# Eight-core graph kernel, head attention: where the mask of a score tile is written into its PSUM bank

## The diff under test

Of the 32 score tiles of a pair 14 no longer get their mask by an identity product in pairs 0 to 2: ScalarE copies `noedge_t` into the bank (j = 3 in every step, j = 1 in the first six), one exponential after the one that freed the bank. The score product is then added onto the copy. In the last pair VectorE makes 20 such copies (three in steps 0, 1, 6 and 7, two in the others), the tiles rotate over five banks, and the reciprocal of the sums of pair 2 is cut into four, one behind the copies of each of steps 2 to 5. VectorE begins the copies of the last pair after the sums of pair 1. The order on TensorE is now tiles 0 and 1, row, tile 2, row, tile 3, context, row, and `project` moves from step 6 to step 7 of the last pair.

```diff
+def mask_by(n):
+    hp, kt, j = n // (4 * T), n // 4 % T, n % 4
+    if n < 3 or j == 0:
+        return PE_MASK
+    if hp == PAIRS - 1:
+        return PE_MASK if kt in DIVIDING and j == 2 else DVE_MASK
+    return ACT_MASK if j == 3 or (j == 1 and kt < T - 2) else PE_MASK
+DIVIDING = range(2, T - 2)
+def tile_bank(n):
+    if n < 4 * T * (PAIRS - 1) or n >= 4 * (T * PAIRS - 2):
+        return 4 + n % 3
+    return (4, 5, 6, 1, 3)[n % 5]
...
+            def masks(kt):
+                for n in range(4 * (T * (PAIRS - 1) + kt), 4 * (T * (PAIRS - 1) + kt + 1)):
+                    if mask_by(n) == DVE_MASK:
...
+                        v.tensor_copy(psum[:, tile_bank(n), :], noedge_t[:, kt, halves[n % 2]]).then_inc(S["dve_mask"], 1)
...
-            for use in slot_order[:-2]:
+            for use in slot_order[:-3]:
                 if use[0] == "max":
                     cut_maxima(use[1])
                 empty(use)
+            for kt in range(T):
+                masks(kt)
+                if kt in DIVIDING:
...
+                    last = v.reciprocal(rl[:, c], psum[:, slot_bank(n), c])
...
-                    a.activation(work[:, n % PROBS, :], psum[:, 4 + n % 3, :], ACT.Exp).then_inc(S["prob_ready"], 1)
+                    a.activation(work[:, n % PROBS, :], psum[:, tile_bank(n), :], ACT.Exp).then_inc(S["prob_ready"], 1)
+                    m = AFTER.get(n - 1)
+                    if m is not None and mask_by(m) == ACT_MASK:
+                        act.wait_ge(S["prob_ready"], n)
+                        a.copy(psum[:, tile_bank(m), :], noedge_t[:, m // 4 % T, halves[m % 2]]).then_inc(S["act_mask"], 1)
...
-                    if n >= 3:
-                        pe.wait_ge(S["prob_ready"], n - 2)
-                    mm(psum[:, 4 + n % 3, :], identb_s[:], noedge_t[:, kt, (j % 2) * HALF:(j % 2 + 1) * HALF],
-                       start=True, stop=False)
+                    if mask_by(n) == ACT_MASK:
+                        pe.wait_ge(S["act_mask"], MASK_COUNT[n])
+                    elif mask_by(n) == DVE_MASK:
+                        pe.wait_ge(S["dve_mask"], MASK_COUNT[n])
+                    else:
+                        if n in BEFORE:
+                            pe.wait_ge(S["prob_ready"], BEFORE[n] + 1)
+                        mm(psum[:, bank, :], identb_s[:], noedge_t[:, kt, halves[j % 2]], start=True, stop=False,
+                           skip_group_check=True)
...
                     scores(hp, kt, (0, 1))
                     row()
-                    scores(hp, kt, (2, 3))
+                    scores(hp, kt, (2,))
                     if kt:
                         row()
+                    scores(hp, kt, (3,))
                     if kt:
                         context(hp, kt - 1)
-                    if hp == PAIRS - 1 and kt == T - 2:
+                    if hp == PAIRS - 1 and kt == T - 1:
                         project()
-                    if rest and not rows and kt >= (T - 2 if hp + 1 < PAIRS else 2):
+                    if rest and not rows and kt >= (T - 2 if hp + 1 < PAIRS else 1):
                         fill(rest.pop(0))
                     row()
```

More of the change, by code:

```diff
@@ L36 @@
 TOP_AT = 5
+PE_MASK, ACT_MASK, DVE_MASK = range(3)
+def mask_by(n):
[10 more added lines that the diff above has]
+    return (4, 5, 6, 1, 3)[n % 5]
+TILES = 4 * T * PAIRS
+BEFORE, AFTER = {}, {}
+for _n in range(TILES):
+    for _m in range(_n - 1, -1, -1):
+        if tile_bank(_m) == tile_bank(_n):
+            BEFORE[_n], AFTER[_m] = _m, _n
+            break
+MASK_COUNT = [sum(mask_by(_m) == mask_by(_n) for _m in range(_n + 1)) for _n in range(TILES)]
 NORM_FIRST = 3
@@ L180, in build @@
                  "proj_ready part1_ready rest_ready part2_ready part3_ready rows0_in keys0_in rows_in maxpart_ready maxrow_ready rowmax_done "
-                 "slot_ready slot_free v_psum v_ready score_ready prob_ready pv_done pair_saved "
+                 "slot_ready slot_free act_mask dve_mask v_psum v_ready score_ready prob_ready pv_done pair_saved "
                  "wh_psum wh_ready f2_ready f1_psum f1_ready fcol_saved alone_ready alone_psum alone_saved "
@@ L519, in cut_maxima @@
                 v.tensor_tensor(c[2], rest, c[1], ALU.subtract).then_inc(S["maxpart_ready"], 1)
+            def masks(kt):
+                for n in range(4 * (T * (PAIRS - 1) + kt), 4 * (T * (PAIRS - 1) + kt + 1)):
+                    if mask_by(n) == DVE_MASK:
+                        if n in BEFORE:
+                            dve.wait_ge(S["prob_ready"], BEFORE[n] + 1)
+                        else:
+                            dve.wait_ge(S["slot_free"], slot_at[("row", PAIRS - 1, T - 1, 1)] + 1)
+                        v.tensor_copy(psum[:, tile_bank(n), :], noedge_t[:, kt, halves[n % 2]]).then_inc(S["dve_mask"], 1)
             dve.wait_ge(noedge_t_ready, T)
-            for use in slot_order[:-2]:
+            for use in slot_order[:-3]:
                 if use[0] == "max":
@@ L525, in _ @@
                 empty(use)
+            hp = PAIRS - 2
+            n = slot_at[("sum", hp)]
+            for kt in range(T):
+                masks(kt)
+                if kt in DIVIDING:
+                    i = DIVIDING.index(kt)
+                    c = slice(i * P, (i + 1) * P)
+                    if i == 0:
+                        dve.wait_ge(S["slot_ready"], n + 1)
+                        dve.wait_ge(S["slot_free"], slot_at[("sum", hp - 1)] + 1)
+                    last = v.reciprocal(rl[:, c], psum[:, slot_bank(n), c])
+                    if i == TH - 1:
+                        link(last)
+                        v.tensor_tensor(ctxn[:, hp, :], pvs[:, hp % 2, :], rl[:], ALU.mult).then_inc(S["slot_free"], 1)
+                        dve.wait_ge(S["slot_free"], n + 1)
+                        dve.sem_inc(S["divided"], 1)
             dve.wait_ge(S["slot_free"], slot_at[("row", 0, T - 1, 1)] + 1)
@@ L921, in project @@
                     slots_free(slot_at[use])
+                pe.wait_ge(S["prob_ready"], 4 * (T * PAIRS - 2))
                 pe.wait_ge(S["ctx_in"], 16 * 4 * (PAIRS - 1))
@@ L958, in scores @@
                     n = 4 * (T * hp + kt) + j
-                    if n >= 3:
-                        pe.wait_ge(S["prob_ready"], n - 2)
-                    mm(psum[:, 4 + n % 3, :], identb_s[:], noedge_t[:, kt, (j % 2) * HALF:(j % 2 + 1) * HALF],
-                       start=True, stop=False)
-                    mm(psum[:, 4 + n % 3, :], k_rows[0:ROWS + PARTS, 2 * hp + j // 2, kt * P:(kt + 1) * P],
-                       q_rows[0:ROWS + PARTS, 2 * hp + j // 2, (j % 2) * HALF:(j % 2 + 1) * HALF],
-                       start=False, stop=True).then_inc(S["score_ready"], 1)
+                    bank = tile_bank(n)
+                    if mask_by(n) == ACT_MASK:
+                        pe.wait_ge(S["act_mask"], MASK_COUNT[n])
+                    elif mask_by(n) == DVE_MASK:
+                        pe.wait_ge(S["dve_mask"], MASK_COUNT[n])
+                    else:
+                        if n in BEFORE:
+                            pe.wait_ge(S["prob_ready"], BEFORE[n] + 1)
+                        mm(psum[:, bank, :], identb_s[:], noedge_t[:, kt, halves[j % 2]], start=True, stop=False,
+                           skip_group_check=True)
+                    mm(psum[:, bank, :], k_rows[0:ROWS + PARTS, 2 * hp + j // 2, kt * P:(kt + 1) * P],
+                       q_rows[0:ROWS + PARTS, 2 * hp + j // 2, halves[j % 2]],
+                       start=False, stop=True, skip_group_check=True).then_inc(S["score_ready"], 1)
             def context(hp, kt):
```

## The computation

```
q, k, v = (h @ Wq, h @ Wk, h @ Wv), split in 8 heads of 16
scores = q @ k.T / sqrt(16)
scores = where(adjacency > 0, scores, -1e9)
w = softmax(scores)
ctx = w @ v
x = x + concat(ctx) @ Wo + bo
```

## Baseline

| what | number |
|---|---|
| time of the profiled execution | 339.73 us |
| span of its slowest core (core 3) | 337.8 us |
| TensorE, VectorE, ScalarE busy in the span | 304.5, 214.7, 155.1 us |
| exponentials of the score tiles, line 710 | 128 of 601 ns |
| identity products, line 961, and score products, line 963 | 128 each |
| row maxima on VectorE, line 461 | 64 of 1223 ns |
| copy of 128x512 from PSUM by ScalarE, line 715 | 600 ns |
| copy of 128x512 by VectorE, line 489 | 0.43 us |
| granted TensorE clock from 150 us to 250 us | 1.00 |
| first identity product of pairs 1, 2, 3 | 152.67, 183.50, 215.58 us |
| last `context` product done, ScalarE takes the sums | 241.82 us |

### One profiled run, no edit

One profiled execution on the slowest core, in us unless ns is written; L12 is line 12 of the kernel. 1 busy time (PEld: TensorE's weight loads), 2 busy tenths in 40 slices (PEclk: granted clock), 3 DMA queues, 4 the chain that ended last, 5 costly groups with the idle time before them and its releaser, 6 DMA issues.

```text
span 337.8 us, 4109 instructions; the slowest of 8 cores (333.9 to 337.8 us)
## 1 busy us (share of the span) xinstructions
PE 304.5 (90%) x1461; PEld 135.5 (40%) x1461; DVE 214.7 (64%) x449; ACT 155.1 (46%) x286; POOL 52.3 (15%) x32
## 2 busy tenths in 40 slices
PE   7698999969757499999999899999899999999995
PEld 2343444426411033323332333222464466644564
DVE  2854556367649848826884986432086877768762
ACT  1306334251700035576555655667314778246780
POOL 4106946098200000000000000000032000110000
PEclk9899999996967569999999999999999999999999
DMA  6988030300289500000000000000000000000000
GB/s 177 327 265 243 1 124 0 114 14 0 55 133 122 64 3 0 0 3 0 0 2 2 17 2 0 1 17 16 3 0 0 3 0 0 2 0 0 3 31 31
DMA packets 6099, 14.99 MB, mean 44 GB/s; under 512 B 1456, under 2 KB 1712, under 8 KB 6080
## 3 DMA queue, kind: packets, MB, share of 16 engines
q1 hardware_dynamic: 5984, 14.55, 17.8%
q0 software_dynamic: 96, 0.20, 0.2%
HBM read 10.63 MB, written 0.52 MB: 33 GB/s over the span
## 4 chain that ended last, share of the span: by engine, by line
PE 75%; DVE 10%; ACT 6%; issue 5%; DMA 2%; POOL 1%; SPq 0%; DVEq 0%; ACTq 0%
PE banks L1133 10%; PE banks L974 9%; PE banks L961 8%; PE banks L963 8%; PE banks L905 7%; PE banks L845 6%; PE banks L800 5%; PE banks L1040 3%; PE banks L834 3%; PE banks L1093 2%; PE banks L1043 2%; PE banks L855 2%; PE banks L857 2%; PE banks L856 2%; DVE xn L364 1%
## 5 line engine op out<-in xcount | busy, mean ns | idle before, releaser
L461 DVE CUSTOM_DVE_ANT_0 h_parts<-banks,noedge 128x1024 bf16<-128x1024 f32 x64 | 76.8, 1223 | 21.0 <-PE banks L905 18.6
L710 ACT ACTIVATE work<-banks 128x512 f32<-128x512 f32 x128 | 67.9, 601 | 46.7 <-PE banks L963 46.5
L905 PE MATMUL banks<-k_rows,q_rows 96*128 96x512 bf16 x128 | 43.2, 436 | 9.0 <-DMA k_rows<-kp 5.8
L961 PE MATMUL banks<-noedge_t,identb_s 128*128 128x512 bf16 x128 | 49.0, 383 | 1.1 <-ACT work L710 1.1
L963 PE MATMUL banks<-q_rows,k_rows 99*128 99x512 bf16 x128 | 48.8, 382 | 0.0
L280 POOL TENSOR_TENSOR rstd<-var,minus_half 128x4 f32<-128x4 f32 x8 | 8.1, 1017 | 201.9 <-DVE var L358 201.9
L294 POOL TENSOR_SCALAR noedge_t<-stage 128x1024 bf16<-128x1024 int32 x8 | 29.7, 3715 | 35.0 <-DMA stage<-in_adj_t 34.6
L1133 PE MATMUL banks<-wh,work 128*128 128x129 f32 x256 | 35.0, 285 | 0.0
L974 PE MATMUL banks<-work,vp 128*32 128x512 f32 x256 | 33.8, 605 | 0.0
L1133 PEld LDWEIGHTS banks<-wh,work 128*128 128x128 f32 x256 | 30.4, 191 | 5.3 <-issue 3.6
L565 DVE SCALAR_TENSOR_TENSOR work<-banks,fcol,work 128x512 f32<-128x512 f32 x32 | 23.2, 746 | 10.5 <-PE banks L1040 10.4
(11 more groups left out here) (146 smaller groups left out, 340.1 us busy)
## 6 DMA issues: line engine op xcount, KB each, us to landing
stage<-in_adj SPq DMA_DIRECT2D x8, 512.0 KB, 11.8
stage<-in_adj_t SPq DMA_DIRECT2D x8, 512.0 KB, 5.3
q_rows<-qp SPq DMA_DIRECT2D x6, 192.0 KB, 6.5
k_rows<-kp SPq DMA_DIRECT2D x6, 192.0 KB, 12.4
late_s<-in_late_pack SPq DMA_DIRECT2D x1, 898.0 KB, 15.6
gru_s<-in_gru_pack SPq DMA_DIRECT2D x1, 643.0 KB, 7.5
xs<-in_x SPq DMA_DIRECT2D x1, 512.0 KB, 4.8
out<-stage SPq DMA_DIRECT2D x2, 256.0 KB, 2.1
```

The source lines that it names most:

```text
L461: v.tensor_tensor_reduce(junk[:, n % 2, :], two_banks(bank), noedge[:, t, :], 1.0, LOWEST, ALU.add, ALU.max, rowmax[:, hp, a * T + t:a * T ...
L710: a.activation(work[:, n % PROBS, :], psum[:, 4 + n % 3, :], ACT.Exp).then_inc(S["prob_ready"], 1)
L905: last = mm(psum[:, bank + h, :], q_rows[0:ROWS, 2 * hp + a, t * P:(t + 1) * P], k_rows[0:ROWS, 2 * hp + a, halves[h]], start=True, stop=True)
L961: mm(psum[:, 4 + n % 3, :], identb_s[:], noedge_t[:, kt, (j % 2) * HALF:(j % 2 + 1) * HALF], start=True, stop=False)
```

## Timing with the edit

Run time went up by 3.0%.

The kernel after takes 350.89 us (median of 4 runs, 350.37 to 351.49) against 340.57 us before: ratio 1.0304, 95% interval 1.0283 to 1.0326, 10.3 us more. Some executions show a lower TensorE clock on the cores of a die and are some per cent longer; all times and ratios here are of the others. The profiled execution took 350.37 us, with a span of 348.3 us on its slowest core (core 5).

What follows compares the result with a forecast made beforehand. TensorE was taken to bound the stage; -1.8 + 5.1 + 0.5 - 0.3 = +3.5 us, lowered to +2.4 us, gave 342.7 us, with 338.5 to 344.8 us in 8 of 10 cases.

Steps and rivals of the forecast that it cites:

- The lengths of the steps: Pairs 0 to 2: steps with rows 4.02 for 4.15 us (-1.8 us), without rows 3.58 for 2.84 (+5.1 us).
- The copies: Copies into PSUM, estimated at 0.6 us; shorter ones would take off up to 3 us, so +3.5 became +2.4 us.
- The first steps of the pairs: First steps of pairs, without context: they add about 0.5 us.
- The last pair: VectorE held by pair 1's sums, first context slips to about 222.6 us, later steps shorten; about 0.3 us gained.
- The way to the other side: Copies last only about 0.4 us, last pair gains over 2 us: about 338.5 us; faster by over 0.2%: chance 0.25.

## Looking back

### Why the prediction had the side right and the size wrong

**The measured outcome and its main cause.** A pair of heads goes in eight steps of four score tiles (0 to 3); five or six steps of pairs 0 to 2 also make "rows" of the next pair. The change made the kernel 10.3 us slower (340.57 to 350.89 us), by waits of TensorE in two places. In the seven steps of pairs 0 to 2 that make no rows, ScalarE's copy for tile 3 comes third in its queue, behind two exponentials of the same step, and TensorE has nothing else to do; with those seven copies put back as identity products the kernel took 345.6 us, 4.9 less. At the start of the last pair VectorE, which must now write six masks, is still at the sums of pair 1; with those six masks made by TensorE the last pair shortened by 5.6 us and the kernel by 4.4. With both put back, and the very first copy as well (tile 3 of the first step of pair 0), the kernel took 340.21 us, as before the change (ratio 0.9999, 0.9981 to 1.0018), though 33 of 41 ScalarE copies and 14 of 20 VectorE copies remained.

**The lengths of the steps: right.** The prediction followed one step: the first exponential begins 0.64 us after the step, a bank comes back 0.65 us after an instruction of ScalarE begins, so tile 3's product starts at 2.27 us, a step with rows takes 4.02 us and one without 3.58. Measured: 2.26, 4.02 and 3.58 us. That the place in the queue sets this, and not ScalarE's load, was shown by moving the same copies one exponential earlier: 3.71 and 3.25 us, and 6.1 us off the kernel. Beside rows TensorE has work to do meanwhile, so there the step even shortened, from 4.15 to 4.02 us; without rows it has none.

**The copies: sized rightly, then hedged away.** The prediction's sum was +3.5 us, and 1.1 us were taken off in case copies into PSUM were shorter than the 0.6 us of an exponential. They took 0.602 us on ScalarE and 0.69 us on VectorE. The Trainium skill, "ScalarE: Activation LUTs", section "Step-by-step: what each stage is for", says that ScalarE writes PSUM faster than SBUF. No run here shows that by itself: the copy from SBUF into PSUM took 0.602 us, the exponential from PSUM into SBUF 0.601 us, and one from SBUF to SBUF in a later stage 0.623 us.

**The first steps of the pairs: too small.** The first steps were put at +0.5 us in all, and the second ones counted among those that shorten. On core 5, against the same core before, the first two steps of pairs 0 to 2 took 3.1 us more, on core 3 1.3 us. Two things were left out. In pair 1 the second step grew by 0.5 us (4.15 to 4.65): ScalarE also saves the sums of the pair before there, and the step's first exponential begins right behind that. And in pair 0 TensorE stood 1.70 us for the very first copy, which came behind the load of the exponential's table (1.28 us) and two exponentials:

```profile
122.71 1.28 ACT L770 ACT_TABLE_LOAD   x1 [30.90 <-PE banks L1034]
...
125.63 0.45 PE L1034 MATMUL banks<-q_rows,k_rows 99*128 99x512 bf16 x1 [1.70 <-ACT banks L774]
```

On cores 1 and 5 the clock was then down again (0.66 from 125 to 130 us), and their pair 0 took 33.9 to 34.0 us, where the others took 32.4 to 32.8. With the copies of the steps without rows put back pair 0 took 31.0 us, and with this first copy and the last pair's first six put back too 30.3 us, where on five of six cores a DMA for pair 1 then set its end.

**The last pair: the term that failed.** It was forecast as a gain of 0.3 us, with the first context at 7.0 us after the pair's start and the later steps each shorter by some 0.45 to 0.7 us. It lost 4.3 us (26.23 to 30.52). The wait for VectorE was in the sum, but three things were put at nothing, without a reason given:

- The clock. TensorE stood for 3.48 us and came back at half clock (0.50 from 225 to 230 us; 1.2 GHz in place of 2.4). With products of no use in that wait the clock stayed at 1.00 and the last pair took 1.8 us less. The Trainium skill, "TensorE: Matmul & The Clock Gate", section "What's actually happening", says that half rate is the resting state and activity lifts it; the trace agrees (0.97 while the clock fell, 0.50 after).
- Steps 6 and 7. Only steps 2 to 5 shortened as forecast, to 2.40 us. From step 6 on the tiles rotate over three banks again (`n >= 4 * (T * PAIRS - 2)` in `tile_bank`), so that the copy for tile 3 has to wait for the first exponential of its own step, as ScalarE's copies do in the pairs before; there the prediction followed this wait, here it did not. Step 6 took 3.34 us where about 2.15 were forecast (0.7 less than 2.85): VectorE, which had a product of 0.69 us ahead of its three copies, was ready 0.12 us before that exponential had freed the bank, so its own queue bound it nearly as much. In step 7 TensorE stood 0.99 us for the last copy, and its context began 2.35 us into the step where about 1.2 was forecast (an estimate: 1.84 us before, less three products of 0.22). These rows of the kernel after show it, first of the timeline of both steps, then of the chain of work that ended last, in step 6:

```profile
241.82 2.10 DVE L562 CAST banks<-noedge_t 128x512 f32<-128x512 bf16 x3
...
245.29 0.39 PE L1032 MATMUL banks<-noedge_t,identb_s 128*128 128x512 bf16 x1
...
246.57 0.69 DVE L562 CAST banks<-noedge_t 128x512 f32<-128x512 bf16 x1 [0.84 <-ACT work L770]
...
247.32 0.39 PE L1034 MATMUL banks<-q_rows,k_rows 99*128 99x512 bf16 x1 [0.99 <-DVE banks L562]
247.64 1.06 PE L1045 MATMUL banks<-work,vp 128*32 128x512 f32 x8
```

```profile
242.59 0.61 ACT work L770
243.22 0.71 DVE banks L562
243.98 0.39 PE banks L1034
```

- The start itself, at full clock, was 0.4 us later than forecast (7.37 us in the run with products in the wait).

1.8 + 2.4 + 0.4 us is the 4.6 us between forecast and measured. Of the three the clock was tested by a run; no run put back the copies of steps 6 and 7, whose share is read from the rows. Against the sum of +3.5 us the rest is in pairs 0 to 2 outside the seven steps: forecast at -1.3 us (-1.8 and +0.5), measured at +0.7.

**The way to the other side.** The prediction let the kernel get faster, to 338.5 us, if copies took only about 0.4 us. None did: on ScalarE they took 0.592 to 0.619 us, on VectorE no less than 0.61 us each.

**The account.** Seven steps at 0.74 us: +5.2. The late start of the last pair: +5.6, of which 1.8 is the clock and 3.8 the wait. What the rest of the last pair won: -1.3. The rest of pairs 0, 1 and 2: +0.7, +0.4 and -0.4. Together +10.2, against 10.14 us in the pair lengths and 10.3 us in the time.

**Behind the stage.** In the runs with a shorter last pair the way from the end of the stage to the last exponential took 89.6 to 89.7 us on many cores, where it took 88.3 to 88.9 us after the change; this hides part of what was won. The traces show what this goes with: how soon the clock falls to half behind the stage. Over the eight cores of all seven kernels traced, that way took 88.3 us on the 13 cores whose clock did not fall there, 88.9 to 89.0 us where it fell 3.4 to 4.0 us behind the stage's end, and 89.6 to 89.7 us where it fell 2.0 to 2.7 us behind it. What stays open is why it falls sooner on one core than on another; no run moved it.

### What to carry to other kernels

When work is moved from the busy engine to an idle one, look at the chain through the new place, not at the idle share: here ScalarE was busy for 17.5 of the 30.8 us of pair 1 before, and still the copy came too late, since in its queue it stands behind work of the same step that itself waits for the busy engine. Put such a copy right behind what frees its buffer, and only into steps in which the busy engine has other work in the meantime: beside rows a step took 3.71 us that way, where it took 4.15 us with the mask on TensorE. No run joined this with the other places put back. When an engine gets a job at the start of a phase, see what its queue holds from the phase before, and count a wait of TensorE as the wait and the half clock after it.

### What was not expected of the hardware

- A single stand of TensorE of 3.48 us was followed by a clock of 0.50 for the next 5 us and of 0.84 for the 5 us behind them, while a wait as long, filled with 18 products into a free bank, left it at 1.00. A stand of 1.6 to 1.7 us at the start of pair 0, on all eight cores, was followed by a fall on two of them.
- A copy of 128x512 from bf16 in SBUF to float in PSUM took 0.69 us on VectorE where it stood alone (six in a row took 3.66 us, 0.61 us each), longer than the 0.60 us on ScalarE.
